# A graph-network kernel: setup moved into the engine orders in small transfers, and 128 rows of zeros behind each table of sums

## The chip, the core and the metric

The kernel runs on one core of one Trainium2 chip. The metric is the time of one execution on the device in microseconds (us). Before the change the median of three runs was 1917.46 us (1916.46 to 1925.67).

## The reference

50,000 nodes with 128 features each are connected by 12,500 edges (src, dst, weight), sorted by dst in the inputs.

```python
# layer 0: three sparse products, summed up, then layernorm
for _ in range(3):
    cur = segment_sum(edge_weight[:, None] * cur[dst], src)   # out[src] += w * cur[dst]
    acc = acc + cur
x = layernorm(x + acc)
# layer 1: messages along the edges, three residual blocks, then layernorm
s = softplus(x)
msg = softplus(s[dst] @ Wj.T + bj) * (edge_attr @ Wg.T)
u = softplus(s @ Wi.T + bi) + segment_sum(msg, src)
for k in range(3):
    u = u + softplus(softplus(u) @ W1[k].T + b1[k]) @ W2[k].T + b2[k]
out = layernorm(x + gate * s + softplus(u) @ Wv.T + bv)
```

Of the 12,500 targets (dst), 9,664 (77%) are no edge's source, so that what the second and third sparse product read for them is zero.

## The kernel before

Nodes without an outgoing edge need only the dense part. The kernel runs the dense part over all nodes in 98 node groups of 512 rows, and over the nodes with edges once more in 25 edge groups, whose rows replace the first results at the end. A group passes through some 45 steps on four engines: load X (SP), statistics and normalisation (VectorE, called DVE in the profile), with the root taken on GpSimd (POOL), four transposes (PE), then eight softplus sites, each an Exp and a Ln on ScalarE (ACT) and a maximum on VectorE, with a matmul between them, at last the products `y`, a second normalisation whose last step stands on ScalarE, and the store (SP). Six groups are in flight (CHAINS = 6), the load of X has two buffers.

Beside the groups, a pipeline prepares the edges. It sorts them by source: one-hot rows of each edge's source are multiplied on PE into a histogram over all nodes (`count hot`, `count`: 25 pieces of four tiles), a scan turns it into positions (`scan`, `table`), and for each node a pointer to the last of its rows is written to `ptr_table`, or `ZROW` if the node has no edge. GpSimd fetches for each edge the pointer of its target (`move ptr`, L662), a second pass over the tiles gives every edge its rank (`row hot` needs all sources on all 128 partitions, in `src_rows`), and indirect DMAs bring the edges' payload (indices, weight, attributes) into sorted order (`sort`, L650). Then come the rounds of the sparse products: GpSimd fetches x by target (`targets`, L667), PE sums up (`seg`), ScalarE takes the sums (`take`), SP stores them to `totals`, and the rounds 0, 1, 2 (L677) fetch rows of `totals` by pointer. `ZROW` is one row of zeros behind the sums: every pointer of a target without edges leads to that row of 512 bytes. After round 2 come 25 messages, the rows of x by source (L672), and the edge groups.

The order of the work on each engine is a list that a planner in the kernel computes when it is built (`plan`): each task has an engine, an occupied time and a latency (`SPAN`), the tasks that it waits for, and a due time. All engines work through their lists in order; semaphores do the waiting.

Before these lists, the kernel has a setup that is written out by hand. On SP: thirteen small parameter DMAs, six DMAs with the edge indices (L543, L544), one DMA that copies all 12,500 sources to all 128 partitions (L545), two with all attributes (L546, L547), the zero rows (L550) and the biases (L553); only then the list with the loads of X. VectorE waits in the same way for the biases, the indices and the attributes (L1106) before its list begins, PE for the indices and the biases.

Of the kernel before, what the change touches and what calls it, by code (L numbers as in the profile page):

```python
# [6 lines left out]
ALU = mybir.AluOpType  # L7
# [17 lines left out]
def gnn_kernel(nc, x, src, dst, attr, weight, Wg, Wi, bi, Wj, bj, Wv, bv, gate, W1, b1, W2, b2, out):  # L25
# [18 lines left out]
    totals = [dram(f"totals{k}", (EP + 1, F), F32) for k in range(3)]  # L44

    with ExitStack() as ctx:
# [83 lines left out]
        zero_row = carve(P)[0:1, :]  # L130
# [17 lines left out]
        msg_ve, msg_rs = carve_e(TPG), carve_e(TPG)  # L148
        msg_shift = msg_ve
# [17 lines left out]
        ve = [sb(f"ve{c}", [P, 2, TPG]) for c in range(CHAINS)]  # L167
        shift = [ve[c][:, 1, :] for c in range(CHAINS)]
        rs = [sb(f"rs{c}", [P, 2, TPG]) for c in range(CHAINS)]
        minus_half = sb("minus_half", [P, TPG])  # L170
# [6 lines left out]
        pads_set, rows_loaded, row_bcast = sem("pads_set"), sem("rows_loaded"), sem("row_bcast")  # L177
# [27 lines left out]
        act_done, dve_done, pe_done, pool_done = ([sem(f"{e}_done{c}") for c in range(CHAINS)] for e in ("act", "dve", "pe", "pool"))  # L205

        dve_front, pool_front = ([sem(f"{e}_front{c}") for c in range(CHAINS)] for e in ("dve", "pool"))
        dve_tail, turned, normed = ([sem(f"{e}{c}") for c in range(CHAINS)] for e in ("dve_tail", "turned", "normed"))
# [7 lines left out]
        GROUPS = NG + EG  # L216
        U, HB = "u", "h"
# [14 lines left out]
        DVE_FRONT = ["stats 1", "mean 1", "var 1"] + ["x1"]  # L232
# [4 lines left out]
        POOL_STEPS = ["rstd 2"]  # L237
# [7 lines left out]
        def norm_on_act(i):  # L245

            return True

        def of_group(i):
# [5 lines left out]
        LAST = ("max", NSTEP - 1)  # L255
        SPAN = {"load": (0.06, 3.0), "store": (0.06, 2.3), "meta": (0.06, 4.0), "near rows": (0.06, 14.0), "total": (0.06, 3.2), "ends": (0.1, 2.5),
                "attr": (0.06, 2.5), "source rows": (0.06, 3.5), "first rows": (0.06, 2.5), "table out": (0.06, 3.5), "gather": (1.26, 4.3),
                "rstd": (1.04, 1.06), "stats": (0.78, 0.87), "mean": (0.26, 0.36), "var": (0.12, 0.17), "turn": (0.11, 0.17), "tiles": (1.03, 1.13),
                "add": (0.61, 0.69), "max": (0.60, 0.68), "max bias": (0.66, 0.75), "cap": (0.335, 0.43), "exp": (0.49, 0.59), "exp bias": (0.575, 0.68),
                "ln": (0.53, 0.63), "copy": (0.50, 0.60), "small": (0.25, 0.35), "tiles act": (1.37, 1.48), "four": (0.44, 0.83), "lin": (0.86, 1.07),  # L260
                "lin bias": (1.375, 1.58), "y": (2.30, 2.53), "products": (0.89, 1.12), "products bias": (1.40, 1.63), "hot four": (1.57, 1.65),
                "count": (0.96, 1.24), "scan": (2.2, 2.3), "offsets": (0.5, 0.7), "table": (3.5, 3.6), "hot one": (0.39, 0.47), "hot rows": (1.35, 1.42),
                "cum": (0.24, 0.52), "place": (0.86, 1.03), "rank": (0.78, 0.86), "pos": (0.3, 0.4), "near": (2.4, 2.5)}
        GROUP_LAG, STEP_LAG = 9.1, 0.77
        tasks, free_banks = {}, []
# [9 lines left out]
        def node_tasks(i):  # L275
            of, use, c = of_group(i)
            due = [i * GROUP_LAG]
# [13 lines left out]
            step("pool", "rstd 1", "rstd", ("dve", "var 1", i))  # L291
# [5 lines left out]
            for k in range(NSTEP):  # L297
# [7 lines left out]
                step("act", ("exp", k), "exp" + bias(k), z)  # L305
# [4 lines left out]
                if 0 < k < NSTEP - 1:  # L310
                    to_u = STEPS[k][0] != U
                    step("pe", ("lin", k), "lin" if to_u else "lin bias", ("dve", ("max", k), i), takes=None if to_u else (i, k + 1))
# [132 lines left out]
        def plan():  # L445
# [24 lines left out]
            for _ in range(len(tasks)):  # L470
# [894 lines left out]
```

## Time and profile before

| | before |
|---|---|
| median of three runs | 1917.46 us |
| profiled execution | 1900.94 us, span 1899.1 us |
| busy share of the span | PE 88%, DVE 88%, ACT 84%, POOL 58% |
| mean granted TensorE clock | 0.972 |
| chain that ended last | DVE 25%, POOL 21%, PE 19%, ACT 16%, issue 9%, DMA 6% |

Busy time is the time in which an engine executes instructions; matmuls overlap and their ends are modelled. A row of the view by stretches gives for each engine the busy time in that stretch. A wait names the instruction that waited and what released it.

### The profile page before, as it was taken

The page shows a single profiled execution, that of the slowest core. Times are in us where ns is not written, and L with a number is a line of the kernel's source. Part 1 is how long each engine was busy: PE and PEld are TensorE (multiplying, and loading weights), DVE is VectorE, ACT ScalarE, POOL GpSimd, SP SyncE. Part 2 cuts the span into 40 slices and gives each one's busy share as a digit, 9 for nine tenths or more (in the row PEclk, how much of TensorE's full clock was granted, in tenths as well). Part 3 has the DMA queues.
Part 4 walks back from the last instruction along what each step waited for, and adds up shares of the span by engine and source line. Part 5 has one row for each costly group of instructions (what it writes and reads, how often), then busy time and mean ns, then how long its engine had stood idle before and what let it go on. Part 6 is the DMA issues. An engine that isn't in the chain of part 4 may idle for free.

```text
span 1899.1 us, 26425 instructions
## 1 busy us (share of the span) xinstructions
PE 1677.9 (88%) x7089; PEld 925.7 (49%) x7089; DVE 1672.7 (88%) x5939; ACT 1602.0 (84%) x3137; POOL 1101.8 (58%) x1088
## 2 busy tenths in 40 slices
PE   0889998999999988998899889989999999999983
PEld 0444554445545445554455455556655544444442
DVE  2999999999999988998898888987999889999972
ACT  0468888888888877998898889988999999999992
POOL 0117778333333346875786677577888874555543
PEclk9999999999999988999999999997999999999996
DMA  7101111111111164445668676564663221111100
GB/s 220 33 33 47 43 35 46 35 53 40 41 47 35 46 152 157 125 126 100 118 119 118 97 118 126 101 103 91 114 111 93 86 83 53 43 41 43 36 22 16
DMA packets 144447, 149.22 MB, mean 79 GB/s; under 512 B 47620, under 2 KB 104562, under 8 KB 144044
## 3 DMA queue, kind: packets, MB, share of 16 engines
q1 hardware_dynamic: 116972, 104.69, 18.3%
q0 software_dynamic: 25744, 42.19, 15.8%
q8 instruction: 58, 0.95, 0.2%
q10 hardware_dynamic: 1584, 0.66, 0.1%
q14 instruction: 89, 0.73, 0.1%
HBM read 92.06 MB, written 55.85 MB: 78 GB/s over the span
## 4 chain that ended last, share of the span: by engine, by line
DVE 25%; POOL 21%; PE 19%; ACT 16%; issue 9%; DMA 6%; SPq 2%; POOLq 0%; ACTq 0%; DVEq 0%
PE bank L923 7%; POOL G L677 7%; DVE EL L1220 4%; ACT EL L769 4%; POOL masks L662 4%; DVE EL L1223 3%; ACT S L777 3%; ACT EL L762 3%; DVE EL L1213 2%; POOL row_buf L667 2%; PE bank L911 2%; ACT EL L760 2%; POOL rs L691 2%; POOL rs L685 2%; DVE X L1124 2%
## 5 line engine op out<-in xcount | busy, mean ns | idle before, releaser
L923 PE MATMUL bank<-EL,wT 128*128 128x512 f32 x1476 | 790.8, 633 | 52.3 <-DVE EL L1223 31.8
L769 ACT ACTIVATE EL<-EL 128x512 f32<-128x512 f32 x984 | 592.3, 630 | 38.8 <-DVE EL L1213 31.7
L760 ACT ACTIVATE EL<-bank,cols 128x512 f32<-128x512 f32 x492 | 328.9, 682 | 47.2 <-PE bank L923 25.8
L923 PEld LDWEIGHTS bank<-EL,wT 128*128 128x128 f32 x1476 | 237.0, 191 | 265.7 <-issue 123.6
L762 ACT ACTIVATE EL<-bank 128x512 f32<-128x512 f32 x492 | 288.3, 592 | 77.2 <-PE bank L923 57.3
L677 POOL DMA_INDIRECT G<-totals,meta x300 | 300.8, 1003 | 84.8 <-issue 81.3
L1223 DVE SCALAR_TENSOR_TENSOR EL<-EL,bank 128x512 f32<-128x512 f32 x492 | 330.5, 676 | 17.6 <-ACT EL L769 15.3
L1220 DVE SCALAR_TENSOR_TENSOR EL<-bank,cols,EL 128x512 f32<-128x512 f32 x369 | 270.6, 741 | 32.6 <-ACT EL L769 31.3
L691 POOL TENSOR_TENSOR rs<-ve,minus_half 128x4 f32<-128x4 f32 x123 | 132.1, 1074 | 205.1 <-DVE ve L1197 203.2
L685 POOL TENSOR_TENSOR rs<-ve,minus_half 128x4 f32<-128x4 f32 x123 | 134.7, 1096 | 189.7 <-DVE ve L1173 187.6
L1213 DVE TENSOR_SCALAR EL<-EL 128x512 f32<-128x512 f32 x492 | 208.4, 431 | 30.2 <-ACT EL L760 27.8
L911 PE MATMUL bank<-gate_diag,S 128*128 128x128 f32 x984 | 209.0, 295 | 0.0
L912 PE MATMUL bank<-wT,EL 128*128 128x128 f32 x984 | 196.3, 282 | 0.0
L777 ACT ACTIVATE S<-S,ve,rs 128x128 f32<-128x128 f32 x392 | 161.0, 486 | 19.0 <-DVE ve L1203 18.6
L911 PEld LDWEIGHTS bank<-gate_diag,S 128*128 128x128 f32 x984 | 154.1, 197 | 29.5 <-issue 29.5
L650 POOL DMA_INDIRECT sorted_rows<-masks,G x100 | 101.2, 1012 | 108.0 <-DVE G L1280 83.0
L912 PEld LDWEIGHTS bank<-wT,EL 128*128 128x128 f32 x984 | 155.5, 199 | 0.0
L701 POOL DMA_INDIRECT out<-masks,out_idx x100 | 103.2, 1032 | 77.7 <-ACT masks L777 51.3
L848 PE MATMUL bank<-ones_bf,bias 3*128 3x512 bf16 x369 | 143.2, 388 | 2.4 <-DVE EL L1223 0.9
L1124 DVE TENSOR_SCALAR X<-X,mv,rs 128x128 f32<-128x128 f32 x492 | 137.2, 344 | 1.0 <-POOL rs L685 0.7
L903 PE MATMUL bank<-S,wT 128*128 128x512 f32 x246 | 127.9, 602 | 10.5 <-ACT S L749 9.5
L1114 DVE BATCH_NORM_STATS2 stats<-X 128x6 f32<-128x128 f32 x492 | 105.9, 276 | 19.0 <-DMA X<-in_x 19.0
(177 smaller groups left out, 2633.1 us busy)
## 6 DMA issues: line engine op xcount, KB each, us to landing
X<-in_x SPq DMA_DIRECT2D x98, 256.0 KB, 2.7
out<-S SPq DMA_DIRECT2D x98, 256.0 KB, 2.3
totals<-G SPq DMA_DIRECT2D x75, 256.0 KB, 3.3
G<-sorted_src SPq DMA_DIRECT2D x1, 6400.0 KB, 20.0
row_buf<-sorted_src SPq DMA_DIRECT2D x25, 256.0 KB, 3.4
X<-totals SPq DMA_DIRECT2D x25, 256.0 KB, 2.8
row_buf<-in_src SPq DMA_DIRECT2D x1, 6250.0 KB, 19.5
G<-totals,meta POOLq DMA_INDIRECT x300, 4.3
```

The source lines that it names most:

```text
L677: pool.indirect_dma_start(G[:, tile(t)], None, totals[what], bass.IndirectOffsetOnAxis(ap=meta_i[:, t, 2:3], axis=0)).then_inc(done, 16)
L760: act.activation(EL[c], bank[:, site_bank(arg, k), :], ACT.Exp, bias=cols[:, SITE_COL[k]:SITE_COL[k] + 1]).then_inc(act_done[c], 1)
L762: act.activation(EL[c], bank[:, site_bank(arg, k), :], ACT.Exp).then_inc(act_done[c], 1)
L769: act.activation(EL[c], EL[c], ACT.Ln, bias=1.0).then_inc(act_done[c], 1)
L777: last = act.activation(Yc[:, tile(j)], Yc[:, tile(j)], ACT.Identity, bias=shift[c][:, j:j + 1], scale=rs[c][:, 1, j:j + 1])
L911: pe.matmul(bank[:, b, tile(j)], S[c][:, tile(j)], gate_diag[:], start=False, stop=False, skip_group_check=True)
L912: mm = pe.matmul(bank[:, b, tile(j)], EL[c][:, tile(j)], wT[:, 2, :], start=False, stop=True, skip_group_check=True)
L923: pe.matmul(bank[:, to, :], wT[:, w_at, :], EL[c], start=False, stop=True, skip_group_check=True).then_inc(pe_done[c], 1)
L1124: last = dve.tensor_scalar(to[:, tile(j)], rows[:, tile(j)], mean[:, j, 0:1], rstd[:, j:j + 1], ALU.subtract, ALU.mult)
L1213: dve.tensor_scalar(EL[c], EL[c], EXP_CAP, None, ALU.min).then_inc(dve_done[c], 1)
L1220: dve.scalar_tensor_tensor(out=to, in0=bank[:, site_bank(arg, k), :], scalar=cols[:, SITE_COL[k]:SITE_COL[k] + 1], in1=EL[c], op0=ALU.add, ...
L1223: dve.scalar_tensor_tensor(out=to, in0=EL[c], scalar=LN_CAP, in1=bank[:, site_bank(arg, k), :], op0=ALU.min, op1=ALU.max).then_inc(dve_don ...
```

## The change

- **Setup in the lists.** The hand-written setup of SP, PE and VectorE becomes tasks of the planner (`columns`, `rows`, `gate`, `split`, `bias rows`, `zero rows`, `ints`, `turn five`, `columns out`, `payload`). The copy of the sources to all partitions is cut into 25 DMAs of 512 sources (`rows wide`), the attributes into 25 of four tiles and one rest (`payload in`). Each engine's list has a time at which it begins (`BEGIN`). The weights' transposes use the banks 4 to 7 in place of 0 to 3.
- **Zero rows.** Each table of sums has 128 rows of zeros in place of one. The pointer of a node without edges is `ZROW + p`, where p is the partition of its entry in the pointer table.
- **Planner.** `SPAN` has new numbers, among them 7.0 in place of 4.3 us for the latency of an indirect DMA.
- **Small things.** The variance is written to the tile in which GpSimd then takes the root in place. The means of the second normalisation wait for the group before on the same chain. The one-hot rows of a tile wait for the read of the tile before in their buffer.

The root stays on GpSimd and the last normalisation on ScalarE.

```diff
-    totals = [dram(f"totals{k}", (EP + 1, F), F32) for k in range(3)]
+    totals = [dram(f"totals{k}", (EP + P, F), F32) for k in range(3)]
...
-        zero_row = carve(P)[0:1, :]
+        zero_at = carve(2)
...
+        W_BANK = 4
...
+        GATHER_LATE = 7.0
...
-... "gather": (1.26, 4.3), "rstd": (1.04, 1.06), ... "tiles act": (1.37, 1.48), ...
+... "gather": (1.27, GATHER_LATE), "power": (1.23, 1.10), ... "tiles act": (1.54, 1.64), ...
...
+        PAYLOAD_DUE, PAYLOAD_LAG, WIDE_DUE, WIDE_LAG = 13, 3.0, 60, 9.0
...
+        task("sp", "columns", None, "columns", 11)
+        task("sp", "rows", None, "rows", 12)
+        task("dve", "gate", None, "gate", 0, ("sp", "columns", None))
+        task("dve", "split", None, "split", 0, ("sp", "columns", None))
+        task("sp", "bias rows", None, "bias rows", 0, ("dve", "split", None))
+        task("sp", "zero rows", None, "bias rows", 50)
+        task("dve", "ints", None, "ints", EARLY, ("sp", "rows", None))
+        task("pe", "turn five", None, "turn five", EARLY, ("dve", "ints", None), takes=("columns", None))
+        task("dve", "columns out", None, "columns out", EARLY, ("pe", "turn five", None), frees=("columns", None))
+        for g in range(EG):
+            task("sp", "rows wide", g, "rows wide", WIDE_DUE + g * WIDE_LAG, ("dve", "row hot", g - 2) if g > 1 else None, ("sp", "rows wide", g - 1) if g else None)
+            task("sp", "payload in", g, "payload in", PAYLOAD_DUE + g * PAYLOAD_LAG)
+        task("dve", "payload", None, "payload", RANK_DUE, ("dve", "columns out", None), *(("sp", "payload in", g) for g in range(EG)))
...
+        BEGIN = {"sp": 0.7, "pool": 3.0, "act": 12.5, "pe": 11.0, "dve": 3.8}
...
-            sp.dma_start(src_rows[:, 0:E], src.rearrange("(o e) -> o e", o=1).to_broadcast([P, E])).then_inc(row_bcast, 16)
-            sp.dma_start(payload[:, 0:FULLT, 4:PW], attr[0:FULLT * P].rearrange("(t p) f -> p t f", p=P)).then_inc(attr_loaded, 16)
-            sp.dma_start(payload[0:TAIL, FULLT, 4:PW], attr[FULLT * P:E]).then_inc(attr_loaded, 16)
-            sp.wait_ge(consts, 1)
-            for k in range(3):
-                sp.dma_start(totals[k][ZROW:ZROW + 1, :], zero_row).then_inc(zero_stored, 16)
...
+                elif op == "rows wide":
+                    if arg > 1:
+                        sp.wait_ge(hi_split, arg - 1)
+                    first, end = arg * GW, min(arg * GW + GW, E)
+                    sp.dma_start(src_rows[:, first:end], src[first:end].rearrange("(o e) -> o e", o=1).to_broadcast([P, end - first])).then_inc(row_bcast[arg % 2], 16)
+                elif op == "payload in":
+                    first, end = arg * TPG, min(arg * TPG + TPG, FULLT)
+                    sp.dma_start(payload[:, first:end, 4:PW], attr[first * P:end * P].rearrange("(t p) f -> p t f", p=P)).then_inc(attr_loaded, 16)
...
+                elif op == "zero rows":
+                    sp.wait_ge(consts, 1)
+                    for k in range(3):
+                        sp.dma_start(totals[k][ZROW:ZROW + P, :], zeros_w[:]).then_inc(zero_stored, 16)
...
-            pe.wait_ge(idx_ready, 1)
-            pe.wait_ge(bias_ready, 48)
...
+            dve.tensor_scalar(zero_at[:, 0:1], row_no[:, 0:1], -1.0, float(-1 - ZROW), ALU.mult, ALU.add)
+            dve.tensor_scalar(zero_at[:, 1:2], row_no[:, 0:1], float(ZROW), None, ALU.add)
...
-            dve.wait_ge(attr_loaded, 32)
-            dve.tensor_copy(payload[:, :, 0], e_cols[:, 0, :])
...
+                elif op == "payload":
+                    dve.wait_ge(attr_loaded, 16 * (EG + 1))
+                    dve.tensor_copy(payload[:, :, 0], e_cols[:, 0, :])
...
-                    dve.tensor_scalar(ptr_i, ptr_f, float(ZROW), None, ALU.add).then_inc(ptr_ready, 1)
+                    dve.tensor_scalar(ptr_i, ptr_f, zero_at[:, 1:2], None, ALU.add).then_inc(ptr_ready, 1)
```

On SP, the order of before at the end of the setup (in_src to row_buf is the copy of all sources, in_edge_attr to masks the attributes, X the node groups' loads):

```order
L545 DMA row_buf<-in_src 128x12500
L546 DMA masks<-in_edge_attr 128x97x64
L547 DMA masks<-in_edge_attr 84x64
L550 DMA totals<-G 1x128 x3
L553 DMA bias<-G 1x16x40 x3
L564 DMA X<-in_x 128x512 x7
```

and of the changed kernel, from the edge indices on:

```order
L567 DMA masks<-in_src 97x128
L568 DMA masks<-in_src 1x84
L567 DMA masks<-in_dst 97x128
L568 DMA masks<-in_dst 1x84
L567 DMA masks<-in_edge_weight 97x128
L568 DMA masks<-in_edge_weight 1x84
L576 DMA masks<-in_edge_attr 128x4x64 x2
L594 DMA X<-in_x 128x512
L576 DMA masks<-in_edge_attr 128x4x64 x4
L594 DMA X<-in_x 128x512
```

The first two loads of X now stand ahead of everything else, further loads between the pieces of the attributes; the copies of the sources come later.

On VectorE, the order of before around the beginning of its list (L1147 is the first one-hot row of the histogram, L1106 the first instruction that waits for the attributes):

```order
L1098 CAST masks<-masks 128x256
L1100 COPY masks<-bank 128x400
L1101 COPY masks<-bank 128x100
L1102 CAST G<-masks 128x100
L1104 MEMSET G 128x256
L1106 COPY masks<-masks 128x100
L1108 COPY masks<-G 128x100
L1109 COPY masks<-masks 128x100
L1147 TENSOR_SCALAR G<-G,masks 128x256
```

and of the changed kernel up to the same first one-hot row (L1152; the front of the groups 0 and 1 stands ahead of this piece, that of group 2 is in it):

```order
L1174 CAST masks<-masks 128x128
L1175 CAST masks<-masks 128x128
L1176 TENSOR_SCALAR masks<-masks 128x128
L1177 TENSOR_SCALAR masks<-masks 128x128
L1178 CAST masks<-masks 128x256
L1119 BN_STATS stats<-X 128x6 x4
L1124 BN_AGGR mv<-stats 128x2 x4
L1211 TENSOR_SCALAR rs<-mv 128x4
L1181 COPY masks<-bank 128x500
L1182 CAST G<-masks 128x100
L1129 TENSOR_SCALAR X_2<-X,mv,rs 128x128 x4
L1152 TENSOR_SCALAR G<-G,masks 128x256
```

The copies for the payload have left this place; they stand behind the pointer table now.

On SP behind the pointer table, before:

```order
L581 DMA ptr_table<-G 128x2x256
L577 DMA out<-S 128x512
L564 DMA X<-in_x 128x512 x2
L577 DMA out<-S 128x512
L564 DMA X<-in_x 128x512 x2
L577 DMA out<-S 128x512
```

and now, with the pieces of the copied sources (in_src to row_buf) among the loads and stores:

```order
L611 DMA ptr_table<-G 128x2x256
L607 DMA out<-S 128x512
L594 DMA X<-in_x 128x512
L573 DMA row_buf<-in_src 128x512
L594 DMA X<-in_x 128x512
L607 DMA out<-S 128x512
L594 DMA X<-in_x 128x512
L573 DMA row_buf<-in_src 128x512
```

23 of the 25 pieces stand in this part, each behind a wait for VectorE's `row hot` two pieces before.

## Rows read from the trace of the kernel before

**Rows 1.** Busy time by stretch: PE, PEld, DVE, ACT, POOL (instructions), clock, DMA share, GB/s

```profile
0.00:46.00 46.00, 3.94 (x16) 3.14 (x16) 8.33 (x34) 2.80 (x5) 2.06 (x14) 1.00 0.77 226
46.00:130.00 84.00, 72.90 (x347) 37.71 (x347) 83.11 (x353) 48.85 (x86) 9.73 (x8) 0.98 0.10 32
130.00:690.00 560.00, 518.41 (x2032) 274.59 (x2031) 543.38 (x2111) 479.25 (x926) 282.04 (x277) 0.99 0.14 43
750.00:870.00 120.00, 111.22 (x487) 62.49 (x485) 112.35 (x381) 111.00 (x214) 87.79 (x88) 0.99 0.43 121
870.00:1240.00 370.00, 332.96 (x1434) 184.01 (x1434) 322.50 (x1033) 334.73 (x644) 266.89 (x263) 1.00 0.68 113
1420.00:1540.00 120.00, 113.03 (x509) 64.81 (x507) 105.63 (x350) 114.55 (x239) 95.20 (x95) 0.99 0.29 86
```

**Rows 2.** SP's queue in order of time: start, duration, line, transfer

```profile
12.25 0.36 SPq L545 DMA_DIRECT2D row_buf<-in_src  x1
...
13.76 29.22 SPq L547 DMA_DIRECT2D masks<-in_edge_attr  x1
...
45.86 1.05 SPq L564 DMA_DIRECT2D X<-in_x  x2
```

**Rows 3.** VectorE in order of time, with idle time before and its releaser

```profile
16.12 0.23 DVE L1094 CAST masks<-masks 128x128 f32<-128x128 int32 x1 [4.79 <-DMA masks<-in_edge_weight]
...
18.51 0.57 DVE L1100 COPY masks<-bank 128x400 f32<-128x400 f32 x1 [1.42 <-PE bank L838]
...
45.58 0.26 DVE L1106 COPY masks<-masks 128x100 f32<-128x100 f32 x1 [25.81 <-DMA masks<-in_edge_attr]
...
45.95 0.28 DVE L1147 TENSOR_SCALAR G<-G,masks 128x256 bf16<-128x256 bf16 x1
...
128.72 1.27 DVE L1235 TENSOR_TENSOR_SCAN G<-G 128x256 f32<-128x256 f32 x2
```

**Rows 4.** Transfers by line: count, KB each, median us from issue to landing

```profile
X<-in_x SPq DMA_DIRECT2D x98, 256.0 KB, 2.7
row_buf<-sorted_src SPq DMA_DIRECT2D x25, 256.0 KB, 3.4
row_buf<-in_src SPq DMA_DIRECT2D x1, 6250.0 KB, 19.5
G<-totals,meta POOLq DMA_INDIRECT x300, 4.3
row_buf<-in_x,meta POOLq DMA_INDIRECT x200, 2.5
edge_space<-sorted_rows SPq DMA_DIRECT2D x25, 128.0 KB, 3.1
```

**Rows 5.** VectorE's groups from 46 to 130 us: count, busy us, mean ns, idle

```profile
L1124 DVE TENSOR_SCALAR X<-X,mv,rs 128x128 f32<-128x128 f32 x24 | 6.7, 342 | 0.0
L1114 DVE BATCH_NORM_STATS2 stats<-X 128x6 f32<-128x128 f32 x24 | 5.2, 279 | 0.6 <-DMA X<-in_x 0.6
L1119 DVE BATCH_NORM_AGGREGATE mv<-stats 128x2 f32<-128x6 f32 x24 | 2.2, 155 | 0.0
L1173 DVE TENSOR_SCALAR ve<-mv 128x4 f32<-128x4 f32 x6 | 1.0, 166 | 0.0
```

**Rows 6.** The page's costliest groups, GpSimd's root of the first normalisation: busy us, mean ns

```profile
L685 POOL TENSOR_TENSOR rs<-ve,minus_half 128x4 f32<-128x4 f32 x123 | 134.7, 1096 | 189.7 <-DVE ve L1173 187.6
```

**Rows 7.** VectorE's waits from 870 to 1240 us: total us, times, longest

```profile
DVE stats L1114 <- DMA X<-in_x: 13.1, 12, 2.5
DVE G L1300 <- DMA G<-totals,meta: 11.7, 14, 1.4
```

**Rows 8.** Two stretches of the messages, columns as in rows 1

```profile
1270.00:1300.00 30.00, 26.95 (x135) 20.11 (x135) 20.75 (x83) 21.27 (x49) 20.79 (x21) 0.77 0.52 90
1330.00:1360.00 30.00, 28.61 (x175) 20.62 (x174) 28.74 (x102) 29.35 (x69) 24.30 (x24) 1.00 0.64 116
```

**Rows 9.** The messages' roots on GpSimd: count, ns min/median/max, first and last start

```profile
L716 POOL TENSOR_TENSOR edge_space<-edge_space,minus_half x25: 997/1042/2412, 1246.6 to 1473.5; 128x4 f32<-128x4 f32 x25
```

More of the change, by code:

```diff
@@ L259, in gnn_kernel @@
-                "add": (0.61, 0.69), "max": (0.60, 0.68), "max bias": (0.66, 0.75), "cap": (0.335, 0.43), "exp": (0.49, 0.59), "exp bias": (0.575, 0.68),
-                "ln": (0.53, 0.63), "copy": (0.50, 0.60), "small": (0.25, 0.35), "tiles act": (1.37, 1.48), "four": (0.44, 0.83), "lin": (0.86, 1.07),
+                "attr": (0.06, 2.5), "source rows": (0.06, 3.5), "first rows": (0.06, 2.5), "table out": (0.06, 3.5), "gather": (1.27, GATHER_LATE),
+                "log": (0.19, 0.30), "root": (0.10, 0.21), "power": (1.23, 1.10), "var": (0.08, 0.165), "stats": (0.77, 0.86), "mean": (0.26, 0.35), "turn": (0.08, 0.16), "tiles": (1.03, 1.12),
@@ L261, in gnn_kernel @@
+                "add": (0.60, 0.68), "max": (0.597, 0.68), "max bias": (0.66, 0.745), "cap": (0.335, 0.42), "exp": (0.478, 0.597), "exp bias": (0.57, 0.685),
+                "ln": (0.522, 0.63), "copy": (0.466, 0.58), "small": (0.25, 0.35), "tiles act": (1.54, 1.64), "four": (0.44, 0.83), "lin": (0.86, 1.07),
                 "lin bias": (1.375, 1.58), "y": (2.30, 2.53), "products": (0.89, 1.12), "products bias": (1.40, 1.63), "hot four": (1.57, 1.65),
-                "count": (0.96, 1.24), "scan": (2.2, 2.3), "offsets": (0.5, 0.7), "table": (3.5, 3.6), "hot one": (0.39, 0.47), "hot rows": (1.35, 1.42),
@@ L263, in gnn_kernel @@
-                "cum": (0.24, 0.52), "place": (0.86, 1.03), "rank": (0.78, 0.86), "pos": (0.3, 0.4), "near": (2.4, 2.5)}
+                "count": (0.88, 1.2), "scan": (2.2, 2.3), "offsets": (0.5, 0.7), "table": (3.5, 3.6), "hot one": (0.39, 0.47), "hot rows": (1.21, 1.29),
+                "cum": (0.22, 0.5), "place": (0.86, 1.03), "rank": (0.62, 0.70), "pos": (0.3, 0.4), "near": (2.4, 2.5), "copy four": (1.01, 1.13),
+                "bit": (0.06, 0.165), "columns": (5.9, 7.9), "rows": (3.2, 5.5), "rows wide": (0.4, 4.0), "payload in": (0.5, 4.0), "gate": (0.9, 1.0),
@@ L264, in gnn_kernel @@
+                "split": (2.6, 2.7), "bias rows": (1.9, 3.8), "ints": (0.9, 1.0), "turn five": (1.2, 1.5), "columns out": (1.2, 1.3), "payload": (0.5, 0.6)}
         GROUP_LAG, STEP_LAG = 9.1, 0.77
+        TAIL_SET, TAIL_LAG = 6, 9.1
         tasks, free_banks = {}, []
@@ L311, in node_tasks @@
                     to_u = STEPS[k][0] != U
-                    step("pe", ("lin", k), "lin" if to_u else "lin bias", ("dve", ("max", k), i), takes=None if to_u else (i, k + 1))
+                    step("pe", ("lin", k), "lin" if to_u else "lin bias", ("dve", ("max", k), i),
+                         ("sp", "bias rows", None) if i < CHAINS and not to_u else None, takes=None if to_u else (i, k + 1))
             step("pe", "y", "y", ("dve", LAST, i), takes=(i, "y"))
@@ L365, in rank_tasks @@
             for g in range(EG):
-                task("dve", "count hot", g, "hot four", g * HOT_LAG, ("dve", "count hot", g - 1) if g else None, ("pe", "count", g - 2) if g > 1 else None)
+                task("dve", "count hot", g, "hot four", g * HOT_LAG, ("dve", "count hot", g - 1) if g else ("dve", "columns out", None), ("pe", "count", g - 2) if g > 1 else None)
                 task("pe", "count", g, "count", g * HOT_LAG, ("dve", "count hot", g), ("pe", "count", g - 1) if g else None)
@@ L372, in rank_tasks @@
             task("pe", "base", None, "lin", EARLY, ("dve", "table", None))
[L373 removed]
+            move_tasks("ptr", None, ("sp", "table", None), ("dve", "payload", None))
             for g in range(EG):
[L375 removed]
+                task("dve", "row hot", g, "hot rows", RANK_DUE + g * TPG * RANK_LAG, ("sp", "rows wide", g), ("pe", "place", (g - 1) * TPG - 1) if g > 1 else None, ("dve", "row hot", g - 1) if g else ("dve", "table", None))
                 for j in range(TPG):
```

224 lines of the change are left out of this document (119 added, 105 removed).

## The prediction

> **What bounds the kernel now.** I read the busy time by stretch first, then the queue of SP and the order of time on VectorE in the first 47 us, then the transfers, then the waits of the stage where the stretches show slack.
>
> The stretches [rows 1] split the span into a head and a long working part. From 0 to 46 us PE is busy for 3.94 us, VectorE for 8.33, ScalarE for 2.80: nothing but setup runs. From 46 to 130 us VectorE is busy for 83.11 of 84 us and from 130 to 690 us for 543.38 of 560 (97%), while PE has 93% and ScalarE 86% there. So up to 690 us the end of each stage is set by the amount of work on VectorE, and whatever lets VectorE begin earlier moves all of it. From 870 to 1240 us, the rounds of the sparse products, no engine is full: VectorE 87%, ScalarE 90%, PE 90%, against 94%, 93% and 93% from 750 to 870 us.
>
> Why VectorE begins so late stands in its order of time [rows 3]. At 18.51 us the index columns come out of PSUM, and nothing more is needed for the first one-hot row. But the next instruction, L1106, waits 25.81 us for the attributes, up to 45.58 us; the first one-hot row starts at 45.95. SP's queue shows what the attributes wait for [rows 2]: the copy of all sources to all partitions (6250 KB) is issued at 12.25 us and lands 19.5 us later [rows 4], at 31.8; the attributes follow it, and the last of their DMAs holds SP for 29.22 us. SP can issue the first load of X at 45.86 only.
>
> **The change, part by part.**
>
> *Head.* SP now issues two loads of X ahead of all else. Two took 1.05 us of SP [rows 2], so that every parameter and index DMA comes about 1.05 us later. Landing takes 2.7 us [rows 4], so the first statistics can run at some 4 us. The front of a group costs VectorE (6.7 + 5.2 + 2.2 + 1.0) / 6 = 2.52 us [rows 5], the fronts of groups 0 and 1 with a root of 1.1 us between [rows 6] are through by about 10 us and lie in time in which VectorE idled before. The indices, at 16.12 us before [rows 3], come at 17.2. PE's turning and the copy out took 18.51 - 16.12 = 2.4 us from there, so they end the index part at 19.6. In between the order puts the front of group 2, whose load stands behind the index DMAs and two pieces of the attributes: issued at 12.25 + 1.05 + under 1 us, about 14, landed at 17 with 2.7 us, at 20 if it queues behind two pieces of 3.1 us [rows 4]. From a landing at 18, its front and its root (2.5 + 1.1) end at 21.6. The first one-hot row therefore starts at about 22 us in place of 45.95: 24 us. By then three fronts are done that stood among the one-hot rows before: 3 x 2.52 = 7.6 us. Together 31.5 us, less 0.4 us for the three payload copies, which now stand behind the pointer table (45.95 - 45.58 us before [rows 3]): 31 us. If load 2 and the index rows are 6 us later than I think, it is 25; the most is 33, with load 2 at 16.5. I take 31. It holds to 690 us because VectorE stays the full engine; counted along its order, the scan comes behind the same work as before (6 fronts, 32 maxima, 2 additions behind `y`), and the end of the ranks behind 46 fronts in place of 45. Behind 690 us nothing in the order shifts the edge stage against the node groups (the first edge group follows 97 fronts in both), so a shift at the start is a shift at the end.
>
> *Where the moved transfers go.* The pieces of the attributes (26 DMAs) are all queued before the sixth load of X. They carry what took 45.58 - 31.8 = 13.8 us before [rows 3, 4], and only `payload`, behind the pointer table some 75 us later, needs them. The 25 copies of 512 sources have the shape of the copies in the messages, which land in 3.4 us [rows 4]; a `row hot` comes every 560 / 25 = 22.4 us [rows 1], and the order issues each copy two `row hot` ahead. Behind a waiting copy on SP stand loads of X and stores; along VectorE's order, at this trace's mean durations, each load of groups 5 to 42 still has 7 us or more of work between its last release and its statistics, against 2.7 us to land. So this costs nothing; if the cover were gone, at most the 3.4 us of each of 25 copies would show.
>
> The Trainium skill speaks against this part: DMA: Bandwidth & Descriptors, Rules for kernel authors, wants many small transfers joined into one, and its section on the anatomy of a DMA gives each a fixed cost of about 2.0 us. By it, 48 more DMAs would be an estimated 96 us of fixed cost, if they stood on the path. The trace agrees that pieces are dearer: 256 KB alone take 3.4 us to land, where 6250 KB together took 19.5, or 0.8 per 256 KB [rows 4]. What decides is whether anything waits for them.
>
> *Zero rows.* The indirect reads of `totals` land in 4.3 us, those of x, with the same 512-byte rows and the same count per DMA, in 2.5 [rows 4]; the DMA share is 0.68 at 113 GB/s in the rounds, but 0.29 at 86 GB/s where x is fetched, from 1420 to 1540 us [rows 1]. The two differ in the addresses: 77% of the targets have no edge, and in rounds 0 to 2 their pointers all lead to one row. The trace of before doesn't show such reads spread over 128 rows, so I bound the gain. Nothing, if the row isn't the cause. At most the time that VectorE waits for data in this stage, 13.1 us for X and 11.7 us for fetched sums [rows 7], together 25 us. The other view gives the same ends: the 370 us at the density of the stretch from 750 to 870 would take 370 x (0.905 / 0.925) = 362 us by ScalarE, 370 x (0.872 / 0.936) = 345 by VectorE. I take 9 us, near ScalarE's 8, because ScalarE is the next full engine. The three larger stores of zeros stand in the first 30 us, where nobody waits for them; the pointer arithmetic has the same instructions as before with a column in place of a number, so nothing.
>
> *Planner numbers.* With 7.0 us for a fetch in place of 4.3 the order leaves more node work between fetch and use: counted along VectorE's order, the messages begin behind 89 fronts in place of 84 and end behind 97 in place of 94. The work stays the same, only its place shifts. By itself I take it as 0, between -10 (fewer waits) and +10.
>
> *Small things.* The root in place, the new wait of the second means (the normalisation of the group before on the chain is long stored by then) and the wait of the one-hot rows for a read on their own engine: the same instructions, 0.
>
> **Sum.** 31 + 9 = 40 us. From the profiled execution's 1900.94 us that leaves 1860.9. The median of the runs, 1917.46, lies 16.5 us above the profiled execution, for a reason that the trace doesn't show; for the timed runs I subtract the same 40: 1877.5 us.
>
> **Rivals.**
>
> *A, only the head counts.* One row of zeros may not be what makes the fetches slow (they also run beside the stores of sums), or what VectorE no longer waits for comes back on ScalarE, at 90% there. For it: the sum of waits is only 25 us in 370. Against: the DMA share. Then 1917.46 - 31 = 1886.5, or 1892 with the late head of 25 us.
>
> *B, the rounds get as dense as the rest.* All 25 us of waits go: 1917.46 - 31 - 25 = 1861.5. For it: the waits are for data, and the data's addresses are what changes. Against: PE and ScalarE are at 90%, and part of VectorE's idle time would only move to them.
>
> *C, the messages starve (the other side).* Messages are long chains of small steps; node groups fill their gaps. They now have 97 - 89 = 8 fronts between them in place of 10. What a thin mixture looks like is in the stretch from 1270 to 1300: VectorE 20.75 of 30 us, ScalarE 21.27, clock 0.77, against 28.74 and 29.35 from 1330 to 1360 [rows 8]. Each such stretch costs 8 us. The messages take 1473.5 - 1246.6 = 227 us [rows 9], seven such stretches, of which one is thin before. If all were, six more would cost 48 us: 1877.5 + 48 = 1925.5. It decides from five on (40 us). Against: from 1330 to 1360 the engines are full with hardly fewer fillers, so one or two more are likelier.
>
> *D, the pieces stand on the path.* The mechanism of the rule above: if each of the 25 copies of sources held up a `row hot`, it would cost 25 x (3.4 - 0.8) = 65 us: 1942.5. Against: 22.4 us between two of them, and VectorE busy at 97%.
>
> **How the numbers follow.** A measurement of this kernel can tell about 0.5%, 9.6 us, from no change. Forecast (25 to 33 us of head, 0 to 20 of rounds, so 1865 to 1892): 0.63. A 0.16, B 0.11, all three faster by more than 9.6 us. C 0.07: faster with one or two thin stretches (0.02), within 0.5% with four to five (0.03), slower with six (0.02). D 0.03: slower (0.02) or, half hidden, the same (0.01). That is faster 0.92, same 0.04, slower 0.04. The range from 1857 to 1897 leaves out D, most of C, and the lower end of B: about 0.15.
>
> **What would show it right or wrong.** In the changed profile the first one-hot row should start at 20 to 25 us, the scan (L1235) at some 128.72 - 31 = 98, in place of 45.95 and 128.72 [rows 3]; VectorE should be at 97% from there to the end of the ranks. The fetches of `totals` should land in 2.5 to 3 us and the DMA share of the rounds fall towards 0.4. If fetches still land in 4 us, the single row wasn't the cause. If ranks end less than 25 us earlier than before, the pieces hold up `row hot`, and VectorE's waits name their DMA. If the gain at the first messages is there and gone at the first edge group, it is C.

## The result and the profile after

The changed kernel takes 1818.6 us (median of 4 runs, 1815.9 to 1820.7), the kernel before beside it 1916.96 us (4 runs, 1913.3 to 1925.7). The ratio is 0.948, 95% interval 0.9446 to 0.9514: 98 us less, where 40 were forecast. The profiled execution took 1820.7 us. Between the two profiled executions the difference is 80 us, since that of before was quicker than all of its timed runs here.

The stretches of the changed kernel, with the columns of [rows 1], cut at the same stages:

```profile
0.00:22.00 22.00, 8.80 (x30) 5.73 (x30) 14.16 (x68) 5.61 (x10) 5.18 (x19) 0.87 0.51 127
22.00:100.00 78.00, 70.04 (x342) 33.85 (x341) 77.97 (x316) 46.66 (x82) 5.87 (x5) 0.99 0.24 60
100.00:650.00 550.00, 518.09 (x2062) 278.72 (x2063) 545.30 (x2149) 491.82 (x947) 290.57 (x281) 1.00 0.21 56
700.00:830.00 130.00, 122.65 (x532) 66.94 (x531) 125.72 (x435) 121.85 (x237) 92.97 (x92) 1.00 0.44 118
830.00:1215.00 385.00, 363.93 (x1540) 200.00 (x1539) 347.86 (x1117) 360.73 (x704) 274.78 (x266) 0.99 0.40 111
1215.00:1400.00 185.00, 173.67 (x995) 119.83 (x996) 172.89 (x632) 177.60 (x402) 150.81 (x144) 0.98 0.43 111
```

Three things are new against [rows 1]. The setup is 22 us long in place of 46. In the stage of the ranks VectorE is busy for 545.30 of 550 us (99.1%, before 97.0). In the rounds (830 to 1215) PE has 94.5%, VectorE 90.4% and ScalarE 93.7%, before 90.0, 87.2 and 90.5; the DMA share is 0.40 in place of 0.68, at 111 in place of 113 GB/s: nearly the same flow of bytes occupies the DMA engines far less.

SP's queue in order of time, which answers to [rows 2]:

```profile
0.73 0.87 SPq L594 DMA_DIRECT2D X<-in_x  x2
...
13.46 0.96 SPq L576 DMA_DIRECT2D masks<-in_edge_attr  x2
14.46 0.80 SPq L594 DMA_DIRECT2D X<-in_x  x1
15.30 2.16 SPq L576 DMA_DIRECT2D masks<-in_edge_attr  x4
```

VectorE in order of time, answering to [rows 3] (L1119 are first statistics, L1152 the first one-hot row, L1271 the scan):

```profile
4.02 1.61 DVE L1119 BATCH_NORM_STATS2 stats<-X 128x6 f32<-128x128 f32 x8
...
17.22 0.23 DVE L1174 CAST masks<-masks 128x128 f32<-128x128 int32 x1 [3.86 <-DMA masks<-in_edge_weight]
...
18.72 0.87 DVE L1119 BATCH_NORM_STATS2 stats<-X 128x6 f32<-128x128 f32 x4 [0.54 <-DMA X<-in_x]
...
22.36 0.28 DVE L1152 TENSOR_SCALAR G<-G,masks 128x256 bf16<-128x256 bf16 x1
...
97.64 1.27 DVE L1271 TENSOR_TENSOR_SCAN G<-G 128x256 f32<-128x256 f32 x2
```

No instruction waits for the attributes any more. The last transfer that VectorE waits for before the one-hot rows is the third load of X, issued at 14.46; it costs 0.54 us.

VectorE's waits in the rounds (820 to 1215 us), answering to [rows 7]:

```profile
DVE EL L1249 <- ACT EL L792: 9.5, 13, 1.6
DVE EL L1256 <- ACT EL L801: 6.6, 13, 1.3
...
DVE stats L1119 <- DMA X<-in_x: 4.3, 9, 0.9
```

The wait for fetched sums (11.7 us) is gone, that for X has fallen from 13.1 to 4.3. What VectorE waits for now is above all ScalarE.

The transfers, answering to [rows 4]:

```profile
X<-in_x SPq DMA_DIRECT2D x98, 256.0 KB, 2.8
...
row_buf<-sorted_src SPq DMA_DIRECT2D x25, 256.0 KB, 3.4
...
row_buf<-in_src SPq DMA_DIRECT2D x24, 256.0 KB, 4.0
```

Where the time went can be read from when each stage starts. Four lines of VectorE before (count, ns min/median/max, first to last start): positions of the ranks (L1280), the messages' product (L1309), their gate (L1342), the edge groups' product (L1157):

```profile
L1280 DVE CAST G<-G x25: 169/170/200, 188.0 to 677.6; 128x4 int32<-128x4 f32 x25
L1309 DVE SCALAR_TENSOR_TENSOR G<-G,row_buf x25: 657/683/708, 1242.2 to 1451.4; 128x512 f32<-128x512 f32 x25
L1342 DVE TENSOR_TENSOR G<-bank,G x25: 652/683/692, 1266.3 to 1522.6; 128x512 f32<-128x512 f32 x25
L1157 DVE SCALAR_TENSOR_TENSOR X<-X,row_buf x25: 671/684/693, 1491.6 to 1793.0; 128x512 f32<-128x512 f32 x25
```

and the same four of the changed kernel:

```profile
L1316 DVE CAST G<-G x25: 169/170/360, 157.8 to 630.5; 128x4 int32<-128x4 f32 x25
L1345 DVE SCALAR_TENSOR_TENSOR G<-G,row_buf x25: 672/679/684, 1220.9 to 1401.4; 128x512 f32<-128x512 f32 x25
L1378 DVE TENSOR_TENSOR G<-bank,G x25: 665/683/692, 1241.9 to 1440.5; 128x512 f32<-128x512 f32 x25
L1195 DVE SCALAR_TENSOR_TENSOR X<-X,row_buf x25: 671/691/720, 1402.9 to 1708.1; 128x512 f32<-128x512 f32 x25
```

The gain is 31 us at the scan, 47 at the end of the ranks (677.6 - 630.5) and 89 at the first edge group (1491.6 - 1402.9), where in both kernels the same 98 node groups have had their statistics. The head explains 31. The rest arises between the scan and the edge groups; behind the first edge group some 9 us of it are lost again, so that 80 are left at the end.

### The profile page after: what moved, and what is told of

It is laid out like the page before. It is cut to its first block, busy times and chain, and to the rows that moved or that the text cites. A ratio compares the mean times of both kernels' runs of the same rounds, so it can differ in the third digit from the quotient of the medians.

```text
span 1818.9 us, 26725 instructions
## 1 busy us (share of the span) xinstructions
PE 1661.6 (91%) x7089; PEld 919.9 (51%) x7089; DVE 1667.0 (92%) x5939; ACT 1596.3 (88%) x3137; POOL 1111.7 (61%) x1090
## 3 DMA queue, kind: packets, MB, share of 16 engines
q1 hardware_dynamic: 130550, 104.89, 20.2%
## 4 chain that ended last, share of the span: by engine, by line
DVE 43%; ACT 19%; PE 17%; POOL 9%; issue 7%; DMA 4%; SPq 1%; POOLq 0%; ACTq 0%; DVEq 0%
PE bank L953 7%; DVE EL L1259 6%; DVE EL L1256 6%; ACT EL L801 5%; DVE EL L1249 4%; POOL G L709 4%; ACT EL L792 4%; DVE X L1129 3%; DVE X L1119 3%; DVE stats L1119 3%; ACT EL L794 3%; ACT S L807 2%; PE bank L940 2%; DVE G L1153 2%; DVE G L1152 2%
## 5 line engine op out<-in xcount | busy, mean ns | idle before, releaser
L1259 DVE SCALAR_TENSOR_TENSOR EL<-EL,bank 128x512 f32<-128x512 f32 x492 | 329.1, 674 | 17.4 <-ACT EL L801 15.4
L1256 DVE SCALAR_TENSOR_TENSOR EL<-bank,cols,EL 128x512 f32<-128x512 f32 x369 | 269.8, 740 | 18.2 <-ACT EL L801 17.1
L723 POOL TENSOR_TENSOR rs<-rs,minus_half 128x4 f32<-128x4 f32 x123 | 134.2, 1091 | 234.5 <-DVE rs L1237 232.8
L717 POOL TENSOR_TENSOR rs<-rs,minus_half 128x4 f32<-128x4 f32 x123 | 137.5, 1118 | 136.1 <-DVE rs L1211 133.9
L807 ACT ACTIVATE S<-S,shift,rs 128x128 f32<-128x128 f32 x392 | 161.1, 488 | 2.4 <-DVE shift L1241 2.3
L871 PEld LDWEIGHTS bank<-ones_bf,bias 3*128 3x128 bf16 x369 | 33.5, 91 | 185.8 <-issue 93.1
```

Of the source, the lines that this page charges most:

```text
L807: last = act.activation(Yc[:, tile(j)], Yc[:, tile(j)], ACT.Identity, bias=shift[c][:, j:j + 1], scale=rs[c][:, 1, j:j + 1])
L1256: dve.scalar_tensor_tensor(out=to, in0=bank[:, site_bank(arg, k), :], scalar=cols[:, SITE_COL[k]:SITE_COL[k] + 1], in1=EL[c], op0=ALU.add, ...
L1259: dve.scalar_tensor_tensor(out=to, in0=EL[c], scalar=LN_CAP, in1=bank[:, site_bank(arg, k), :], op0=ALU.min, op1=ALU.max).then_inc(dve_don ...
```

## The experiments

Each is a change to the changed kernel, but for the fourth, which is one to the kernel before. The first four ran on one chip beside the kernel before (1919.97 us); by its ratio of 0.948 the changed kernel stands at 1820.1 us there. The next four ran on a second chip (kernel before 1919.3), the last four on a third (1907.7).

**One row of zeros, all else as in the changed kernel.** The lists of all engines are the same; only the addresses of the fetches differ.

```diff
-            dve.tensor_scalar(zero_at[:, 0:1], row_no[:, 0:1], -1.0, float(-1 - ZROW), ALU.mult, ALU.add)
+            dve.tensor_scalar(zero_at[:, 0:1], row_no[:, 0:1], 0.0, float(-1 - ZROW), ALU.mult, ALU.add)
-            dve.tensor_scalar(zero_at[:, 1:2], row_no[:, 0:1], float(ZROW), None, ALU.add)
+            dve.tensor_scalar(zero_at[:, 1:2], row_no[:, 0:1], 0.0, float(ZROW), ALU.mult, ALU.add)
```

> The changed kernel, but every pointer of a target without edges leads to the first of the 128 rows of zeros again. Of the 98 us that the change gained by the medians (80 between the two profiled executions), the head explains 31. Theory Z (the single row is what slows the fetches, and the rounds and messages with them): some 40 us come back, 1850 to 1865, the share of the fetches' queue in the rounds rises from 14% to above 35%. Theory P (the planner's numbers made the rounds dense): 1815 to 1835, with the share of the queue high all the same. Theory H (a head that ends earlier is worth more than its own length): 1815 to 1830.

Measured: 1847.0 us (ratio 0.9628, 0.9581 to 0.9676), so the rows are worth 27 us on these lists. The queue of the fetches (880 to 1200 us; packets, MB, share of the 16 DMA engines' time) with one row:

```profile
q0 software_dynamic: 5523, 11.26, 44.1%
```

and in the changed kernel:

```profile
q0 software_dynamic: 5616, 11.47, 14.6%
```

and in the kernel before:

```profile
q0 software_dynamic: 6057, 12.38, 46.3%
```

Nearly the same bytes in packets of the same size occupy the engines three times as long when most of them come from one row. VectorE's waits with one row, from 820 to 1215 us as above:

```profile
DVE stats L1119 <- DMA X<-in_x: 22.3, 14, 4.2
DVE S L1221 <- PE bank L941: 10.6, 9, 3.5
DVE EL L1249 <- ACT EL L792: 8.6, 8, 2.3
```

It waits for X, loaded by another queue. From 880 to 1200 us the share of all queues together is 0.68 in place of 0.42, and a load of X takes a median of 4.2 us to land in place of 2.8: the busier DMA engines slow the loads beside the fetches. And the loss grows behind the rounds, which these lines show (first correction at the start of the rounds, messages, edge groups):

```profile
L1341 DVE TENSOR_TENSOR edge_space<-bank,edge_space x4: 289/292/294, 830.5 to 1478.0; 100x128 f32<-100x128 f32 x4
...
L1345 DVE SCALAR_TENSOR_TENSOR G<-G,row_buf x25: 673/681/693, 1243.6 to 1431.9; 128x512 f32<-128x512 f32 x25
...
L1195 DVE SCALAR_TENSOR_TENSOR X<-X,row_buf x25: 672/692/752, 1433.4 to 1736.8; 128x512 f32<-128x512 f32 x25
```

Against the changed kernel it is 2 us late at the rounds' start (830.5 against 828.8), 23 at the first message, 30 at the first edge group.

**The old numbers of the planner** (`SPAN` as before, 4.3 us for a fetch among them, and the two `msg ends` under the old names; head and zero rows kept).

```diff
-... "gather": (1.27, GATHER_LATE), ... "power": (1.23, 1.10), ... "hot rows": (1.21, 1.29), ...
+... "gather": (1.26, 4.3), ... "power": (1.04, 1.06), ... "hot rows": (1.35, 1.42), ...
```

> The changed kernel with the planner's numbers of before for all tasks that both kernels have (4.3 us in place of 7.0 for a fetch among them); the 128 rows of zeros and the head stay. Theory P: 30 us or more come back, 1850 or above, and VectorE is at 97% in the ranks in place of 99%. Theory Z: under 10 us, 1815 to 1830. Theory H: under 10 us.

Measured: 1854.5 us (0.9673, 0.9628 to 0.9718). The numbers that I had priced at 0 are worth 34 us.

**The head alone** (both edits above together).

> The changed kernel with one zero row in use and the planner's numbers of before: of the change only the head in the engine orders is left. My prediction priced this at 31 us: 1886. Theories Z and P both expect that, 1880 to 1890. Theory H expects 1850 or below.

Measured: 1883.2 us (0.9826, 0.9778 to 0.9874). Against the kernel before, the head with its new order of the work gives 36.8 us.

**The zero rows alone, in the kernel before.**

```diff
-    totals = [dram(f"totals{k}", (EP + 1, F), F32) for k in range(3)]
+    totals = [dram(f"totals{k}", (EP + P, F), F32) for k in range(3)]
...
-                    dve.tensor_scalar(ptr_i, ptr_f, float(ZROW), None, ALU.add).then_inc(ptr_ready, 1)
+                    dve.tensor_scalar(ptr_i, ptr_f, zero_at[:, 1:2], None, ALU.add).then_inc(ptr_ready, 1)
```

> The kernel before with 128 rows of zeros in place of one, all else as it was. My prediction priced this at 9 us of 0 to 25: 1908. Theory Z: 30 to 50 us faster, 1867 to 1887. Theories P and H: less than 15 us, above 1902.

Measured: 1888.65 us (0.9847, 0.9802 to 0.9893), 31.3 us. VectorE's waits from 870 to 1240 us, to be held against [rows 7]:

```profile
DVE EL L1214 <- ACT EL L760: 11.8, 14, 2.2
DVE ve L1204 <- POOL rs L691: 8.0, 11, 1.2
...
DVE stats L1115 <- DMA X<-in_x: 0.8, 3, 0.4
...
DVE G L1301 <- DMA G<-totals,meta: 0.2, 1, 0.2
```

Of the 24.8 us of waits for data 1.0 is left. Other waits have come up in most of their place: 8.0 us for GpSimd's root, none before, 5.6 us more for ScalarE and some 4 us more for PE. Between the profiled executions of these two the gain is only 11 us (1900.94 - 1889.99): the kernel before scattered over 1898 to 1928 us in all series, and its profiled execution was a quick one.

From these four, the same part has two or three prices:

| part | prices, us | forecast |
|---|---|---|
| head | 36.8 (before to head alone), 34.2 (zeros alone to old numbers) | 31 |
| zero rows | 31.3, 28.7, 27 | 9 |
| planner numbers | 36.1 (head alone to one row), 34 (old numbers to changed) | 0 |

The rows were priced on three different orders, each time with the order left as it was, so these 27 to 31 us are their own. The two prices of the head compare the same two orders of the work, once with one row and once with 128, and so do the two of the numbers. That 36.8 + 36.1 + 27 give the whole 100 is so by construction, since these kernels form a chain from before to changed; what the runs add is that a part costs about the same at either place in the chain. What remained open was why numbers that only order the same work are worth 35 us.

**Two rows of zeros** (pointers on two rows, 64 partitions each).

```diff
...
+            link(dve.tensor_scalar(pos_idx[:, 1:2], pos_idx[:, 0:1], 6, None, ALU.logical_shift_right))
...
```

> The changed kernel with the pointers of targets without edges on two rows of zeros (by the upper bit of the partition) in place of 128. Share of the fetches' queue in the rounds, 44 to 46% with one row and 15% with 128: if reads of one row are served one after the other, two rows halve what is above the 15%, to some 30%, and the time lies near 1835. If it is the nearness of the addresses and not the row itself, the share stays above 40% and the time near 1847.

Measured, one run: 1820.7 us, and for the fetches from 880 to 1200 us

```profile
q0 software_dynamic: 5619, 11.47, 19.2%
```

A miss: two rows give nearly all that 128 give, where I had expected half. So the price isn't in proportion to the readers of a row. Nor does it come from the nearness of the addresses, for which a share above 40% was expected: the two rows lie side by side. The fetches land in a median of 3.1 us over the run, where it was 4.3 in [rows 4]; for the changed kernel itself no landing is recorded.

**Three groups of numbers, each put back by itself:** 4.3 us for a fetch; the root's and the last normalisation's numbers; the four of the ranks.

```diff
-        GATHER_LATE = 7.0
+        GATHER_LATE = 4.3
```
```diff
-... "power": (1.23, 1.10), ... "tiles act": (1.54, 1.64), ...
+... "power": (1.04, 1.06), ... "tiles act": (1.37, 1.48), ...
```
```diff
-... "count": (0.88, 1.2), ... "hot rows": (1.21, 1.29), "cum": (0.22, 0.5), ... "rank": (0.62, 0.70), ...
+... "count": (0.96, 1.24), ... "hot rows": (1.35, 1.42), "cum": (0.24, 0.52), ... "rank": (0.78, 0.86), ...
```

> The changed kernel with the planner's latency of a fetch at 4.3 us again; every other number stays. Putting back all numbers cost 36 us by the medians (18 of it by the end of the ranks, where no such fetch is waited for). Theory F (the latency of the fetch carries what is gained behind the ranks): 1830 to 1840, with the ranks ending at 630 us as now. Theory O (the occupied times of the root and of the last normalisation carry it): 1816 to 1825.

> The changed kernel with two of the planner's numbers put back: the root on GpSimd (1.04 us occupied in place of 1.23) and the last normalisation on ScalarE (1.37 in place of 1.54). In the trace they take 1.05 to 1.16 and four times 0.484, in line some 1.54. Theory O: most of the 36 us come back, 1840 to 1855, and the ranks end at 640 to 650 us in place of 630, because ScalarE and with it VectorE run behind the plan. Theory F: under 8 us, up to 1827.

> The changed kernel with the numbers of the rank stage put back (rank 0.78 for 0.62, row hot 1.35 for 1.21, count and cum). Theory R (too long numbers of the ranks make the plan leave VectorE idle): the ranks end at 640 us or later, 1830 to 1840. Theories O and F: under 6 us, 1814 to 1825.

Measured, beside 1919.3 of the kernel before: 1840.9 (0.9587, 0.9562 to 0.9613), 1860.2 (0.9686, 0.9656 to 0.9717) and 1852.5 us (0.9647, 0.9619 to 0.9675). Over the changed kernel (1819.5 us by its ratio) these are 21, 41 and 33 us; together 95 where all numbers at once cost 34. So the prices of single groups don't add up to that of all. The last two missed what their own theories expected (1840 to 1855 and 1830 to 1840 us): each takes longer than that, and the ranks end at 634.7 and 638.2 us, where 640 or later was expected.

**Numbers moved by 2 or 3 ns.** `exp` 0.480 for 0.478, `max` 0.600 for 0.597, and, on the old numbers, `exp` 0.492 for 0.490. Each moves its number by at most 0.5%. The theory is that any nudge draws another list with a time of its own; its rival, that the new numbers order better because they are truer, has a nudge cost nothing. The first leaves VectorE's list as it was up to its 379th of 3742 entries and puts another at most places from there on.

```diff
-... "exp": (0.478, 0.597), ...
+... "exp": (0.480, 0.597), ...
```
```diff
-... "max": (0.597, 0.68), ...
+... "max": (0.600, 0.68), ...
```
```diff
-... "exp": (0.490, 0.59), ...
+... "exp": (0.492, 0.59), ...
```

> The changed kernel with one planner number moved by 2 ns (Exp 0.480 in place of 0.478 us). It moves VectorE's list from its 379th of 3742 instructions on. Theory T (truer numbers make truer plans): as good as the changed kernel, 1813 to 1825. Theory L (any number moves thousands of instructions, the time scatters over some 40 us, and the numbers of the change are one good draw of it): 1828 to 1860.

> The changed kernel with another planner number moved by 3 ns (the maximum 0.600 in place of 0.597 us), which moves VectorE's list from its 158th instruction on. Theory T: 1813 to 1825. Theory L: 1828 to 1860.

> The kernel of the second experiment (the changed one with all planner numbers of before, 1854.5) with Exp at 0.492 in place of 0.490 us. Theory T: 1849 to 1860 again. Theory L: anywhere from 1830 to 1875, and over 6 us from 1854.5.

Measured: 1850.55 (1847.9 to 1852.1), 1863.2 (1862.9 to 1866.6) and 1869.9 us (1862.4 to 1876.0), on a chip where a kernel with the changed kernel's lists (next experiment) took 1821.2. So 2 or 3 ns of a number cost 29 and 42 us, as much as all old numbers together; on the old numbers they cost 15, against the 1854.5 us of another chip.

The mean granted clock of TensorE differs too: 0.978 in the profiled execution of the changed kernel, 0.966 and 0.964 in those of its two neighbours, 0.966 to 0.973 with one group put back. No run tells whether it fell because TensorE idled more in these orders, or whether a lower clock made them long. How much goes with it differs: with the changed kernel's own lists (next experiment) an execution at 0.971 took 7 us more than one at 0.979 (1825.65 and 1818.42), in the kernel before one at 0.964 took 30 us more than one at 0.974. But a difference of the size of the nudges doesn't need it: with the old numbers the profiled execution took 1849.4 us at 0.978.

Yet one part holds under all of them. The last rank's position stands at 630.5 us in the changed kernel, at 632.3 and 630.9 in its two neighbours, at 633.7, 634.7 and 638.2 with one group put back, but at 648.7, 649.6 and 649.7 with the old numbers, always behind 163 or 164 of the 492 steps L1259 and the statistics of 44 to 46 groups. VectorE from 100 to 630 us (columns of [rows 1]), with the old numbers:

```profile
100.00:630.00 530.00, 489.25 (x1925) 259.24 (x1925) 513.05 (x2000) 456.43 (x878) 269.13 (x265) 0.99 0.18 53
```

in the changed kernel:

```profile
100.00:630.00 530.00, 500.34 (x1989) 269.70 (x1990) 526.98 (x2084) 472.69 (x910) 281.65 (x272) 1.00 0.19 55
```

and with `max` 3 ns longer, the slowest of the neighbours:

```profile
100.00:630.00 530.00, 498.49 (x1997) 272.26 (x1997) 526.17 (x2079) 471.04 (x909) 278.55 (x271) 0.99 0.18 56
```

VectorE does 13 to 14 us more work in the same 530 us with the new numbers, nudged or not. Its waits there sum to 12.6 us with the old numbers (5.9 for roots of GpSimd, 6.5 for ScalarE) and to 14.7 when these are nudged, but to 0.9 in the changed kernel and to 1.7 and 1.4 in its two neighbours. For that part the rival holds: it belongs to the numbers.

Behind the ranks the theory holds, it is the list. From the last rank to the first edge group the changed kernel takes 772 us; with 4.3 us for a fetch 781, with the old numbers 788 and, these nudged, 804, with the two nudges of the new ones 791 and 803, with the two other groups 802 and 792, all with spread rows and with 98 groups at the end. VectorE's waits with `max` 3 ns longer, 100 to 1700 us:

```profile
DVE EL L1249 <- ACT EL L792: 27.4, 32, 2.0
DVE stats L1119 <- DMA X<-in_x: 20.6, 11, 11.6
DVE EL L1259 <- ACT EL L801: 20.0, 29, 2.7
DVE S L1221 <- PE bank L941: 14.2, 13, 2.2
DVE EL L1256 <- ACT EL L801: 12.0, 22, 1.9
```

and in the changed kernel:

```profile
DVE EL L1249 <- ACT EL L792: 17.4, 28, 1.6
DVE stats L1119 <- DMA X<-in_x: 14.5, 13, 8.2
DVE EL L1256 <- ACT EL L801: 13.8, 28, 1.3
DVE EL L1259 <- ACT EL L801: 11.9, 24, 1.8
DVE S L1221 <- PE bank L941: 7.3, 10, 1.6
```

All waits together are 123 us in place of 85. Four kinds are longer by 6 to 10 us each, for ScalarE, X and PE; others, as that of L1256, are shorter. No one wait explains the difference.

**The copy of the sorted sources on ScalarE's queue.** The largest wait left in the changed kernel is 8.2 us for a load of X behind this copy of 6400 KB.

```diff
-                    sp.dma_start(G[:], sorted_src.rearrange("t p -> (t p)").rearrange("(o e) -> o e", o=1).to_broadcast([P, EP])).then_inc(srow_loaded, 16)
+                    act.dma_start(G[:], sorted_src.rearrange("t p -> (t p)").rearrange("(o e) -> o e", o=1).to_broadcast([P, EP])).then_inc(srow_loaded, 16)
```

> The changed kernel, with all lists as they are, but the copy of the sorted sources to all partitions (6400 KB, 19.7 us) issued from ScalarE's queue in place of SP's. In the changed kernel a load of X issued 8.4 us behind it takes 12.9 us, and VectorE waits 8.2 us for it. If the load then no longer lands behind the whole copy, that wait goes and the time falls by 4 to 8 us, to 1811 to 1815. If the two share the transfer engines anyway, it stays at 1818, or rises by up to 3 us where ScalarE waits for the store of the sources.

Measured: 1821.2 us (1818.4 to 1825.7): no gain. SP's queue with the copy gone from it:

```profile
649.46 0.30 SPq L618 DMA_DIRECT2D sorted_src<-edge_space  x1
659.47 0.34 SPq L594 DMA_DIRECT2D X<-in_x  x1
```

and VectorE's wait from 632 to 700 us:

```profile
DVE stats L1123 <- DMA X<-in_x: 9.7, 1, 9.7
```

The copy starts at 652.99 us from the other queue and lands 20.2 us later, at 673.2. The load issued at 659.47 lets VectorE go on at 673.86, so it still lands with the copy (670.2 and 671.83 in the changed kernel). It isn't the queue that held it. What copy and load still share are the DMA engines.

None of the twelve was faster than the changed kernel.

## Why the prediction was wrong

Of the 98 us, 40 were forecast. The step that failed is the one that put the planner's numbers at 0; the term of the zero rows was also too small by 18 to 22 us.

**Head: right where it can be read by itself.** The steps hold one by one. Indices at 17.2 us (17.22), first one-hot row at about 22 (22.36), scan at 98 (97.64). The fronts of groups 0 and 1 fill idle time from 4.02 us on. Counted at the scan the gain is exactly the 31 us forecast. Over the whole kernel 34 to 37 were measured, but the head also draws a new order of the work, and one nudge of that order took 15 us back. How much of the 31 us reaches the end isn't shown more closely.

**Moved transfers at 0: right.** The copies land in 4.0 us (3.4 taken), and VectorE's waits from 100 to 630 us, 0.9 us in all, name no DMA. Rival D fell by that. The Trainium skill (DMA: Bandwidth & Descriptors, Rules for kernel authors) advises to join small transfers into a large one and calls those under 64 KB mostly overhead. The copied pieces here have 256 KB, and the trace still shows them dearer than their share of one large copy, 4.0 us to land against 0.8. But nothing waits for a piece, and the one large copy is what held the head up. The 2.0 us that the prediction took as the cost of each DMA stand in the Trainium skill (DMA: Bandwidth & Descriptors, Anatomy of one DMA) for DMAs issued from GpSimd, while these pieces are issued from SP.

**Zero rows: the cause right, the size wrong.** "At most the time that VectorE waits for data in this stage, 13.1 us for X and 11.7 us for fetched sums [rows 7], together 25 us", of which I took 9; measured 27 to 31. The share of the DMA engines fell to 0.40, as foretold. But the bound was no bound, for two reasons that the runs show. It was read from one execution of one order of the work: with one row in the changed kernel's order the wait for X alone is 22.3 us. And it counted VectorE's waits inside the stage, while the loss grows on behind it, 23 us at the first message and 30 at the first edge group. The value of 9 came from ScalarE being the next full engine at 90%; it went to 93.7% and PE to 94.5. A busy share of 90% was no ceiling. Rival A is excluded: 9 us of rows forecast, none in A, 27 measured.

**Planner numbers: this step failed.** "The work stays the same, only its place shifts. By itself I take it as 0, between -10 (fewer waits) and +10." Measured 34 to 36 (29 between the profiled executions). The work did stay the same. But the place decides which engine waits, and I had looked at one number, the 7.0 us for a fetch, and at how many fronts it moves. Some 18 us are the ranks (649 to 631 us), where VectorE's 3% of idle time stood in [rows 1] and I called it full; the new numbers take it to 0.6%. The rest, from 772 against 788 us behind the ranks less some 5 us given back in the edge groups, is within what 2 ns do: as far as the runs tell, luck. On the seven lists tried beside the change's own the time with spread rows lies from 1841 to 1870 us; the change's own, 1818.6, lies below all of them. So it is the best of eight on a wide scatter. Its four executions had a granted clock of 0.977 to 0.980, which one execution of the old numbers' list reached and none of the other six lists. Why just this order has the fewest waits isn't shown: I have no reading that tells a good list from a bad one before it runs.

**Messages (rival C): the other way.** Behind 91 groups' statistics in place of 86 they did not starve: 1215 to 1400 us has VectorE at 172.89 of 185 us and a granted clock of 0.98, before 0.91 from 1240 to 1420. From first to last gate they take 198.6 us (1241.9 to 1440.5) in place of 256.3, with fewer node groups beside them. Rival B, with 25 us for the rows, was nearer to what they are worth than my 9, but with them it still reached 1861.5 only: the numbers are missing there too.

The range, 1857 to 1897, was made from terms that I could read on VectorE. A term for the list as a whole wasn't in it.

## What to carry to other kernels

Where a planner orders the work from a table of durations, an edit of that table is an edit of the whole kernel: price it by nudging one number by a few ns and timing, before believing any effect of its size, and count a gain as the number's own only where it survives the nudge (the ranks did, the rest did not). A row that many indirect reads share is worth spreading, even over two. What it costs is read from the share of the DMA engines at equal bytes, and shows on loads of other queues and in later stages too, so one engine's waits in one stage don't bound it.

## What the runs showed of the hardware

- Fetches of the same size and count cost the DMA engines three times as much when most read one row: 44.1 to 46.3% of the 16 engines' time for 11.3 to 12.4 MB, against 14.6% for 11.47 MB over 128 rows and 19.2% over two. Why two suffice stays open.
- The kernel before ran in 1898 to 1928 us over all series, each variant within 8 us of its own median, though in three or four runs each. One shared row alone isn't the cause: with the new head it gave 1844 to 1851 and 1882 to 1888 us. The scatter goes with TensorE's mean granted clock: the four fastest executions on record (1898 to 1904 us) had 0.972 to 0.975, the two slowest (1927 and 1928) 0.962 and 0.964. Which of the two follows from the other stays open.
- A load of 256 KB beside a copy of 6400 KB is late whichever queue issues the copy: VectorE's wait was 8.2 us behind it on the same queue, 9.7 us with it on another (one load each).
